# TensorE's program for six local-attention layers as one flat loop over 48 turns instead of a nested loop by layer

**Trace summary.** The page is one execution under the profiler, slowest core; times in us unless marked ns, Lnnn a source line. Parts: engine busy times, 40 slices in busy tenths (PEclk is TensorE's granted clock), DMA queues, the critical chain, the costliest instruction groups (busy, mean ns, idle before and its releaser), DMA issues.

```text
span 2103.5 us, 76146 instructions
## 1 busy us (share of the span) xinstructions
PE 1886.2 (90%) x32736; PEld 1389.6 (66%) x32736; DVE 1465.2 (70%) x2569; ACT 1122.6 (53%) x1294; POOL 1260.1 (60%) x724
## 2 busy tenths in 40 slices
PE   6999977889999989899989999898999899999984
PEld 4787863566766667676666666676766666666673
DVE  2454447677777768687768787686878687777764
ACT  2433323455656555566556566565665556665651
POOL 0000006776867677677768677677777677777750
PEclk8999987999999999999999999999999999999996
DMA  3000001223213141222232121312121322222220
GB/s 111 1 0 0 0 1 38 56 61 92 75 40 77 40 120 48 57 60 57 60 104 64 49 69 50 120 38 67 50 69 48 109 59 58 60 58 59 58 56 21
DMA packets 70354, 118.94 MB, mean 57 GB/s; under 512 B 18384, under 2 KB 21584, under 8 KB 68560
## 3 DMA queue, kind: packets, MB, share of 16 engines
q1 hardware_dynamic: 70096, 115.20, 20.2%
HBM read 19.72 MB, written 1.05 MB: 10 GB/s over the span
## 4 chain that ended last, share of the span: by engine, by line
PE 61%; issue 11%; POOL 7%; ACT 3%; DVE 3%; POOLq 0%; ACTq 0%; DVEq 0%
PE psum L456 22%; PE psum L335 9%; PE psum L504 8%; PE psum L477 7%; PE psum L518 6%; PE psum L496 5%; POOL t L1046 4%; PE psum L524 3%; ACT v_sb L597 2%; PE psum L468 2%; POOL xs L1018 1%; POOL t L1025 1%; ACT cur L661 0%; POOL sums L1035 0%; ACT sq L587 0%
## 5 line engine op out<-in xcount | busy, mean ns | idle before, releaser
L456 PE MATMUL psum<-cur,xs 128*128 128x512 f32 x1152 | 582.4, 630 | 35.2 <-issue 11.8
L1025 POOL TENSOR_TENSOR t<-t 128x1024 f32<-128x1024 f32 x192 | 451.5, 2361 | 7.6 <-DVE t L871 7.6
L1046 POOL TENSOR_TENSOR t<-t,nrm 128x1024 f32<-128x1024 f32 x192 | 363.3, 1913 | 125.4 <-DVE shift L894 125.4
L869 DVE TENSOR_TENSOR t<-psum,rot_l 128x1024 f32<-128x1024 f32 x192 | 234.1, 1219 | 213.1 <-ACT sq L587 186.2
L587 ACT ACTIVATE sq<-psum 128x1024 f32<-128x1024 f32 x192 | 197.0, 1026 | 344.2 <-PE psum L456 344.2
L1035 POOL TENSOR_TENSOR sums<-sq 128x512 f32<-128x512 f32 x192 | 244.2, 1272 | 220.3 <-ACT sq L587 220.3
L456 PEld LDWEIGHTS psum<-cur,xs 128*128 128x128 f32 x1152 | 203.3, 196 | 210.6 <-issue 170.1
L335 PEld LDWEIGHTS psum<-ident,t 128*128 128x128 f32 x1664 | 194.3, 145 | 93.3 <-issue 91.0
L335 PE MATMUL psum<-ident,t 128*128 128x128 f32 x1664 | 216.5, 280 | 26.9 <-POOL t L1046 24.8
L1052 POOL TENSOR_TENSOR prob<-prob,rden 128x1024 f32<-128x1024 f32 x96 | 182.5, 1901 | 95.9 <-DVE rden L915 95.9
L496 PEld LDWEIGHTS psum<-pT,v 64*64 64x64 f32 x12288 | 192.4, 136 | 65.9 <-issue 65.9
(11 more groups left out here) (107 smaller groups left out, 2823.2 us busy)
## 6 DMA issues: line engine op xcount, KB each, us to landing
v<-v_sb SPq DMA_DIRECT2D x576, 128.0 KB, 2.3
v<-v_sb SPq DMA_DIRECT2D x288, 64.0 KB, 2.0
stage<-weights SPq DMA_DIRECT2D x6, 1561.5 KB
stage<-weights SPq DMA_DIRECT2D x6, 1024.0 KB
out<-x_state SPq DMA_DIRECT2D x2, 512.0 KB, 3.2
stage<-scales SPq DMA_DIRECT2D x6, 128.0 KB
cur<-wv SPq DMA_DIRECT2D x1, 512.0 KB, 4.7
cur<-wo SPq DMA_DIRECT2D x1, 512.0 KB, 4.6
```

The lines of the kernel that those rows point to most:

```text
L456: last = nc.tensor.matmul(pair[:, c:c + BANK], xs[:, n * P:(n + 1) * P], cur[:, at + c:at + c + BANK], start=True, stop=True)
L869: nc.vector.tensor_tensor(c1, src.rearrange("p (h d) -> p h d", d=HD), own, ALU.mult)
L1025: nc.gpsimd.tensor_tensor(t1[:, t, half, :], t1[:, t, half, :], t2[:, half, :], ALU.add)\
L1046: nc.gpsimd.tensor_tensor(r, r, n, ALU.mult).then_inc(done[name], 1)
```

**Timings so far.**

| | before |
|---|---|
| median of three runs | 2106.07 us |
| the profiled execution's own time | 2105.3 us |
| its span in the trace | 2103.5 us |
| mean granted TensorE clock | 0.954 |
| TensorE matmul busy | 1886.2 us (90%), 32736 instructions |
| VectorE busy | 1465.2 us (70%) |
| GpSimd busy | 1260.1 us (60%) |
| ScalarE busy | 1122.6 us (53%) |
| chain that ended last | TensorE 61%, "issue" 11%, GpSimd 7%, ScalarE 3%, VectorE 3% |
| instruction queues | q8: 199 packets, 3.26 MB; q14: 59 packets, 0.48 MB |

**Task.**

```python
for i in range(DEPTH):            # 6 layers
    x = attn_layer(shift_tokens(x), Wqkv[i], q_scale[i], k_scale[i], Wo[i]) + x
    x = ffn_layer(shift_tokens(x), ln_g[i], ln_b[i], W1[i], b1[i], W2[i], b2[i]) + x

def attn_layer(x, Wqkv, qs, ksc, Wo):      # 16 heads of 64, windows of 32
    q, k, v = jnp.split(x @ Wqkv, 3, -1)
    q, k = rotary(l2norm(q) * qs), rotary(l2norm(k) * ksc)
    return local_attention(q, k, v) @ Wo   # own and previous window, softmax
def ffn_layer(x, g, bln, W1, b1, W2, b2):
    a, gate = jnp.split(layernorm(x, g, bln) @ W1 + b1, 2, -1)
    return a * gelu(gate) @ W2 + b2
```

**Modification.** TensorE alone leaves the nested loop: `flat` writes turns 0 to 4 out once, runs turns 5 to 47 as one loop, and then the last four. As the loop's turns are all the same code, no turn can have a wait of its own for a new layer. So the `qk` and `values` semaphores now count instances: ScalarE adds one in every turn, behind a weight copy where there is one and otherwise by itself, and TensorE's q0 and V0 wait for that count in every turn. The waits for `outputs` and `ffn` leave TensorE's program; ScalarE orders the first by a wait for its own copy. ScalarE's copy of the q and k weights, or the count in its place, moves from behind `outputs(0)` to the head of the turn. The programs of VectorE, GpSimd, SyncE and ScalarE keep the nested loop.

```diff
+FIRST = ("q0", "V0")
...
+def flat(eng, body):
+
+    for g in range(TURNS):
+        body(Step(g, g, None))
+    with eng.Fori(TURNS, INSTANCES) as g:
+        body(Step(g, g, None))
+    for g in range(INSTANCES, INSTANCES + TURNS - 1):
+        body(Step(g, g, None))
...
             def next_layer(layer):
-                for name in ("qk", "values", "outputs", "rotary", "ffn"):
+                for name in ("qk", "values"):
+                    sp.wait_ge(stepped[name], upto(layer * SEQS))
+                    sp.sem_inc(sp_passed, 1)
+                for name in ("outputs", "rotary", "ffn"):
...
                         pe.wait_ge(done["take"], upto(i))
-                        if step.first(name):
-                            pe.wait_ge(stepped["values" if kind == "V" else "qk"], upto(step.layer))
+                        if name in FIRST:
+                            pe.wait_ge(stepped["values" if kind == "V" else "qk"], upto(i))
...
                         pe.wait_ge(done[f"evO{n}"], upto(i))
-                        if step.first(name) and n == 0:
-                            pe.wait_ge(stepped["outputs"], upto(step.layer))
...
                         pe.wait_ge(done["evxn"], upto(i))
-                        if step.first(name):
-                            pe.wait_ge(stepped["ffn"], upto(step.layer))
...
-            turns(pe, turn)
+            flat(pe, turn)
...
                         nc.scalar.activation(cur[:, C_WO:C_W1], stage[:, C_WO:C_W1], ACT.Copy).then_inc(stepped["outputs"], 1)
+                        act.wait_ge(stepped["outputs"], upto(step.layer))
...
                         nc.scalar.activation(cur[:, C_V:C_WO], stage[:, C_V:C_WO], ACT.Copy).then_inc(stepped["values"], 1)
+                    elif step.on("evv0"):
+                        act.sem_inc(stepped["values"], 1)
...
                         nc.scalar.activation(cur[:, C_QK:C_V], stage[:, C_QK:C_V], ACT.Copy).then_inc(stepped["qk"], 1)
+                    elif step.on("sq0"):
+                        act.sem_inc(stepped["qk"], 1)
...
                 value_weights()
+                query_weights()
                 values(0)
                 weights(0)
                 values(1)
                 output_weights()
                 outputs(0)
-                query_weights()
                 centred()
```

More of the change, by code:

```diff
@@ L423, in claim @@
                     for b in range(bank, bank + BANKS[name[:-1] if name[-1].isdigit() else name]):
-                        user, i = last_user(place, b)
+                        user, i = holder(place, b)
                         if user is None or user in waited or (name, user) == ("M1", "M0"):
@@ L428, in claim, with holder @@
                         pe.wait_ge(done[FREED[user]], upto(i))
-                def last_user(place, b):
+                def holder(place, b):
                     for user, bank in reversed(jobs[:place]):
```

**Outcome.** Faster: a run takes 4.6% less time than it did.

The changed kernel takes 2010.89 us, the median of four runs (2001.32 to 2017.58), against 2106.53 us for the kernel before beside it: ratio 0.9537, 95% interval 0.9493 to 0.9582, or 96 us less. The profiled execution took 2017.58 us with a span of 2015.5 us, 88.0 us less than the span before.

The account below looks back on a forecast made before the run. TensorE was taken to bound the local layers, with late code as most of the excess. A layer falling from 286.0 to 268 us, over five transitions, gives 90 us: 2106 - 90 = 2016 us, range 1990 to 2045.

Parts of the forecast that it names:

- TensorE's code stops arriving late: TensorE, layers 1 to 5: the 22.7 us a layer over eight turn-6 lengths is mostly late code, which the flat loop ends.
- step that a repeated loop body brings no code: TensorE's loop: turn 6 repeats the body and brought no code, so flat turns 6 to 47 all repeat resident code.
- the earlier q and k copy: Once a layer: copying the q and k weights earlier takes 1.90 us off TensorE's path.
- The sum: Layers: 286.0 falls to 8 x 33.0 + 4 = 268 us, 18 less; 90 us over five transitions between layers.
- the weight loads still compete with the stores of v: Next layer's weight load against v stores: the competition stays, at about 3 us a layer.
- V0's wait for ScalarE's count would hide: At V0 in each turn: ScalarE's last exponential ends 1.27 us before V0's start, so the new wait should cost nothing.
- The 33.0 us for each of a layer's eight turns: TensorE's turns in a layer: each would take 33.0 us, against 35.75 a turn before.
- The rival: Every turn's end: branch stall about 2 us, V0's wait 1 more; 43 turns cost 129 us, about 2145; slower at 0.03.

**Why the prediction was right, and where it missed.**

The prediction was 2016 us in a range of 1990 to 2045, with a chance of 0.94 for faster. The kernel measured 2010.89 us, 0.9537 of the time before. (V0 is the fourth of TensorE's 24 jobs in a turn, and a turn is counted from the start of one V0 to the next; turns 0 to 4 of each layer stood written out in TensorE's old program, 5 to 7 were its inner loop.)

**The main cause: TensorE's code stops arriving late, since one turn's code stays with the engine.** This is what the prediction held. Through layers 1 to 4 the code queue of TensorE (q8) brought 132 packets before and none after, and in layers 1 to 5 TensorE's idle time put down to "issue" fell from 72.9 us to 1.3. With a flat loop of two turns in its body, which does the same matmuls in the same order, it brought 287 in all instead of 37 and the kernel took 2166.52 us instead of 2010.89. The prediction's step that a repeated loop body brings no code stood in none of its rows, which show turn 0 alone; the trace bears it out: in turn 6 of the kernel before (1092.53 to 1125.44) q8 brought no packet. The DMA queues of the kernel before from 585.07 to 1733.43 us and of the changed one from 590.75 to 1658.30, layers 1 to 4 in both (packets, MB, share of 16 engines):

```profile
q1 hardware_dynamic: 41664, 74.07, 23.7%
q8 instruction: 132, 2.16, 0.8%
q14 instruction: 42, 0.34, 0.1%
```

```profile
q1 hardware_dynamic: 41664, 74.07, 26.0%
q14 instruction: 42, 0.34, 0.1%
```

The missing line of q8 is the strongest sign here: same data traffic, no code for TensorE. The Trainium skill's page "Runtime: NRT & Kernel Launch" (Instruction fetch mechanics) says that code comes in blocks of 16 KiB or 256 instructions and that TensorE holds 128 KiB of it. The trace agrees on the block: 3.26 MB over 199 packets is 16.4 KB each. An estimate from that page: 643 matmuls and 643 weight loads are some five blocks, which fit into eight, and two turns' ten do not; the two bodies measured here fall on those two sides. The packets give the size too: 132 over four layers are 33 a layer, for five written-out turns and one loop body, so 5.5 a turn.

**The loop and not the copy.** The nested loop put back, with everything else kept, left 2093.81 us (0.9934 of before). The flat loop without the early copy took 2019.38 us (0.9559). So the loop with its waits makes 4.4% and the copy the small rest. The prediction gave the earlier q and k copy 1.90 us a layer; in the nested loop turn 0 fell by 4.3 us with it (38.57 to 34.31), and in the flat loop by 2.3 (35.97 to 33.69).

**A stall costs more than its idle time.** In the old kernel's turn 5, TensorE idled 2.67 and 1.78 us for code and then ran four projection matmuls in 3.78 us instead of 1.98. The timeline of TensorE, and the windows of all engines at that place (us, busy us with instructions of PE, PEld, DVE, ACT and POOL, granted clock, DMA share, GB/s):

```profile
1070.73 0.43 PE L496 MATMUL psum<-pT,v 64*64 64x32 f32 x5 [2.67 <-issue]
...
1075.39 0.44 PE L477 MATMUL psum<-kTs,qTs 64*32 64x64 f32 x7 [1.78 <-issue]
1075.76 3.78 PE L456 MATMUL psum<-cur,xs 128*128 128x512 f32 x4
```

```profile
1071.00:1075.80 4.80, 3.02 (x135) 2.11 (x133) 0.00 (x0) 1.02 (x1) 1.60 (x1) 0.50 0.73 252
1075.80:1079.50 3.70, 3.70 (x8) 1.53 (x6) 3.04 (x3) 0.00 (x0) 0.00 (x0) 0.50 0.64 168
```

0.50 is the 1.2 GHz level, granted behind the 2.67 us idle stretch. Not every stall was followed by it: behind the 1.87 us that TensorE idled at its outer branch in the same kernel, the granted clock stayed at 1.00 (1155.56 to 1160.69) and 16 output matmuls took 2.05 us. In the totals: idle time for "issue" fell by 62.5 us, matmul busy time by 25.0 and the waits for the q and k copy by 9.4, while V0's new wait took 7.2 back and waits for GpSimd's t went from 24.8 to 30.5. That sums to 84 of the span's 88.0 us.

**The sum.** The prediction had a layer fall from 286 to 8 x 33.0 + 4 = 268 us and took that five times for 90 us. The layers measured 266.9 us (mean of layers 1 to 4, 287.1 before). Four layers gave 80.8 us and the last, which has no load and no branch behind it, 13.8, so 94.6; the stretches ahead of layer 1 and behind layer 5 gave 6.7 of it back. Three terms inside were off and nearly cancelled, and that the sum came so close is partly luck:

- That the weight loads still compete with the stores of v, for about 3 us a layer, missed. Turn 5 took 32.92 us against 32.75 in turns 2 and 4, though its DMA share was 0.50. The stores did get slower, from 2.3 and 2.0 us to landing (128 and 64 KB, turn 6) to 3.8 and 5.9 in turn 5, but TensorE did not wait longer for it. In the old kernel the load did hurt: with loads of 64 columns in two of its transfers turn 5 fell from 40.80 to 37.08 us. There the time went into TensorE's stalls for code (2.67 and 1.78 us against 0.48 and 1.95 with the small loads).
- That V0's wait for ScalarE's count would hide held in the ordinary turns and missed at the end of layers 1 to 4. The 1.27 us of slack were read at turn 6's V0, from a ScalarE that goes round its inner loop. At a layer's end VectorE stalls 3.05 us at its outer branch, so ScalarE's last exponential comes late, and ScalarE stalls 2.37 us at its own. Turn 7 takes 35.68 us against 33.10, a term that the sum did not have: about 10 us over four edges. The chain of the changed kernel there (the first "issue" is VectorE's behind its branch, the second ScalarE's):

```profile
1114.61 3.05 issue
...
1119.15 1.14 DVE mx L919
1120.31 1.24 DVE prob L920
...
1121.83 2.37 issue
```

- The 33.0 us for each of a layer's eight turns was a little high: turns 1, 2 and 4 take 32.73 to 32.76 us.

With ScalarE's outer loop over layers written out, which takes away its outer branch, the kernel took 2014.90 us, no less: TensorE met the lateness of VectorE some 4 us further on, in the next layer's turn 0. With VectorE's written out too it took 1998.08 us, and turn 7 33.1. Each branch back to code that was brought anew had such a stall: TensorE's outer branch 1.87 us before the change, the other engines' 3.05 and 2.37, and the branch of a two-turn body 2.56, while the one-turn body's cost nothing that a trace shows. The same section of the Trainium skill's page "Runtime: NRT & Kernel Launch" says that a taken branch whose target is not in the current window of two pages (its blocks of 16 KiB) has to wait for a fetch. The long branches agree; the one-turn body does not, as by its 5.5 packets it is longer than two blocks and yet branched back without a stall, so for TensorE the measurement decides. That section also says that kernels prefer full unrolling where possible; for TensorE here the measurement decides the other way.

**The rival did not come.** The way to end slower was that every turn's end would pay an outer branch's stall of 2 us and V0 another 1, for 2145 us. The changed kernel shows no stall for code at the end of a turn in layers 1 to 5. The two-turn body comes nearest to that case, with 2166.52 us, but by another sum: 45.8 us of its stalls stand at the branch, at 20 of its passes, and 105 us at the lines of two jobs inside the turns (74.0 and 31.3).

**What to carry to other kernels.**

When an engine near its limit shows "issue" time, idle time that nothing in the profile releases, compare its written-out stretches with the later passes of its loops, in time and in packets on its code queue. If a pass is short enough to stay with the engine, give it one body by moving the per-layer exceptions to engines with slack, and do not let the body grow past that size: twice the body cost about 7.5% here (1.0254 against 0.9537 of the kernel before). A new wait on another engine has to be checked where that engine takes its longest branch, not in an ordinary turn. Two engines can stall there at once, as here, and then removing one stall can show nothing.

**What the runs showed of the hardware.**

- The loop's body size changes the cost of the same instructions: 37 code packets and 27.5 us of "issue" on TensorE with one turn in the body, 287 packets and 159 us with two.
- A weight load of 2.6 MB made the turn beside it 3.7 to 5.0 us longer while TensorE's code was arriving, and 0.2 us when none was, at 145 GB/s in that turn.
- Stalls of 1.62 us (two-turn body) and of 2.67 and 1.78 us (kernel before) were followed by four matmuls at a granted clock of 0.50 or 0.51, which took 3.67 and 3.78 us where they take 1.98 otherwise; a stall of 1.87 us at the outer branch was followed by none at the lower clock.
- Engines with few instructions have the problem too: VectorE and ScalarE, with some 45 and 24 timed instructions a turn, stall 3.05 and 2.37 us at an outer branch, and writing that loop out for both brought 13 us (2010.89 to 1998.08, medians of two sets of runs, with intervals of 0.9493 to 0.9582 and 0.9458 to 0.9506 that overlap a little; the layer's 264.3 against 266.9 us in the traces says the same).
